# Cross attentions in units of four key tiles, and expert weights split ahead, in a two-layer decoder on one core

**Profile.** The page is one execution under the profiler, slowest core; times in us unless marked ns, Lnnn a source line. Parts: engine busy times, 40 slices in busy tenths (PEclk is TensorE's granted clock), DMA queues, the critical chain, the costliest instruction groups (busy, mean ns, idle before and its releaser), DMA issues. The chain is left out here.

```text
span 759.6 us, 14820 instructions
## 1 busy us (share of the span) xinstructions
PE 639.3 (84%) x5564; PEld 470.3 (62%) x5564; DVE 607.7 (80%) x1230; ACT 445.8 (59%) x714; POOL 327.6 (43%) x362
## 2 busy tenths in 40 slices
PE   2686989999999266789999869899999978698993
PEld 1475779999988133223333247799999875565663
DVE  4875799999993849898886156999999947899997
ACT  1626679788874014146667617788888735265551
POOL 2581716555587610121112310165555868165631
PEclk9869999999999559799999989999999996799997
DMA  7200000000000000000000000000000003011000
GB/s 245 72 1 2 1 1 2 3 1 2 1 2 1 0 1 0 0 1 1 1 1 1 1 1 1 1 2 2 2 2 2 1 4 104 9 29 56 28 0 28
DMA packets 9369, 11.64 MB, mean 15 GB/s; under 512 B 972, under 2 KB 7256, under 8 KB 9304
## 3 DMA queue, kind: packets, MB, share of 16 engines
q1 hardware_dynamic: 9160, 10.78, 4.7%
q10 hardware_dynamic: 144, 0.01, 0.0%
HBM read 10.26 MB, written 0.52 MB: 14 GB/s over the span
## 5 line engine op out<-in xcount | busy, mean ns | idle before, releaser
L841 ACT ACTIVATE BIG<-BIG,PBIAS 128x512 f32<-128x512 f32 x208 | 141.7, 708 | 28.3 <-DVE BIG L910 28.0
L870 DVE TENSOR_TENSOR RM<-PS,RM 128x512 f32<-128x512 f32 x192 | 128.1, 677 | 14.5 <-ACT BIG L849 10.9
L849 ACT ACTIVATE BIG<-PS 128x512 f32<-128x512 f32 x208 | 120.8, 582 | 23.1 <-PE PS L777 15.8
L910 DVE TENSOR_TENSOR BIG<-BIG,PS 128x512 f32<-128x512 f32 x200 | 131.0, 676 | 0.0
L761 POOL CAST BIG<-BIG 128x512 f16<-128x512 f32 x96 | 58.6, 611 | 137.0 <-ACT BIG L841 133.2
L763 POOL TENSOR_TENSOR BIG<-BIG 128x512 f16<-128x512 f32 x96 | 111.8, 1164 | 7.7
L775 PE MATMUL PS<-QH,CT 128*128 128x256 f16 (+1 forms) x408 | 112.0, 274 | 1.6 <-PEq L645 1.0
L776 PE MATMUL PS<-QL,CT 128*128 128x256 f16 (+1 forms) x408 | 112.0, 275 | 0.0
L777 PE MATMUL PS<-QH,CT 128*128 128x256 f16 (+1 forms) x408 | 111.9, 274 | 0.0
L805 PE MATMUL PS<-VN,BIG 128*128 128x129 f32 x832 | 111.9, 277 | 0.0
L1273 ACT ACTIVATE BIG<-PS 128x1024 f32<-128x1024 f32 (+3 forms) x96 | 73.3, 812 | 64.2 <-PE PS L1219 64.2
(11 more groups left out here) (233 smaller groups left out, 1217.7 us busy)
## 6 DMA issues: line engine op xcount, KB each, us to landing
BIG<-in_L_ffn_W SPq DMA_DIRECT2D x16, 256.0 KB, 3.1
VN<-in_ctx SPq DMA_DIRECT2D x1, 3200.0 KB
SQUARES<-in_squares SPq DMA_DIRECT2D x1, 960.0 KB, 5.3
ROWS_ALL<-in_rows SPq DMA_DIRECT2D x1, 576.0 KB, 6.4
X<-in_x SPq DMA_DIRECT2D x1, 512.0 KB, 4.4
SQUARES<-in_squares SPq DMA_DIRECT2D x1, 512.0 KB, 5.1
out<-X SPq DMA_DIRECT2D x2, 256.0 KB, 2.4
BF_ALL<-in_bf_squares SPq DMA_DIRECT2D x1, 96.0 KB, 5.1
```

The source lines that it names most:

```text
L841: act.activation(slot(b), slot(b), ACT.Exp, bias=PBIAS[0:rows_of(chunk(b)[1]), :]).then_inc(s_pr, 1)
L849: act.activation(slot(b), score_bank(b), ACT.Copy).then_inc(s_scc, 1)
L870: dve.tensor_tensor(r, score_bank(b), r, ALU.max).then_inc(s_ring, 1)
L910: dve.tensor_tensor(s2, s2, m.unsqueeze(1).broadcast_to([P, 2, QW]), ALU.subtract).then_inc(s_sub, 1)
```

**Old kernel.**

| | before |
|---|---|
| time, median of 3 runs | 761.99 us (760.98 to 762.07) |
| the profiled execution's own time / span | 761.32 us / 759.6 us |
| busy, share of the span: TensorE, VectorE | 84%, 80% |
| busy: ScalarE, GpSimd | 59%, 43% |
| granted TensorE clock, mean | 0.927 of full speed |
| maximum and subtraction over 128x512 (L870, L910) | 128.1 us and 131.0 us |
| probabilities split on GpSimd (L761, L763) | 58.6 us and 111.8 us |
| weights split on GpSimd (L1436, L1440, L1442) | 17.8, 20.1 and 19.3 us |

**Reference program.**

```python
# both layers: q from x (1024 x 128), k and v from ctx (6404 x 128), one head
scores = jnp.einsum('bqd,bkd->bqk', q, k)
attn = jax.nn.softmax(scores, axis=-1)
x = jnp.einsum('bqk,bkd->bqd', attn, v)
...
# layer 1, at the end: 8 experts, 128 -> 512 -> 128, two of them kept per token
probs = jax.nn.softmax(flat @ gate_W, axis=-1)
topk_w, topk_idx = jax.lax.top_k(probs, TOP_K)
...
out = 0.5 * jax.nn.gelu(flat @ shared_W + shared_b, approximate=False)
for e in range(n_exp):
    h = jax.nn.gelu(flat @ W1[e] + b1[e], approximate=False)
    out = out + combine[:, e:e + 1] * (h @ W2[e] + b2[e])
```

**Patch.** A unit of the cross attention is now four key tiles in two banks (13 units per chunk, the last with two tiles and the tail), in a ring of 20 slots of 1024 columns with a lag of 18 units. The subtraction and the exponential are one operation of 1024 columns, as is the maximum once the lead is over; ScalarE's copy stays one operation per bank. The maxima are turned in a bank of their own. 9 of the 12 whole units, 36 of 50 tiles, use f16 parts. In the tail ScalarE makes 5 of the high parts and VectorE 2 of the low parts. GpSimd splits four experts' weights at the start of the second attention and two more between its units, each expert into a home of its own, and the last two at the start of the expert stage. The high part of the weights is a copy instead of a product, and the expert loops are written out. One clearing of key rows on GpSimd moves by one stage.

```diff
...
+            "cross_probs_high_by_scalar", "cross_probs_low_by_vector"))
         ROWSET = sb("ROWSET", [P, 3, HPG])
         ROWSUM = sb("ROWSUM", [P, 3])
         ROWKIND = sb("ROWKIND", [P, 3])
@@ -679,29 +681,34 @@
                     dve.wait_ge(s_cb, n + 1)
...
 
-        SCORE_BANKS = 4
         MAX_BANK, OUT_BANK = (4, 5), (6, 7)
-        BLOCKS = KT // 2 + 1
+        WIDE = 2 * HALF
+        BLOCKS = KT // 4 + 1
         ALL = QCHUNKS * BLOCKS
-        LAG = 38
-        TURN_AT, DIAGONALS_AT, SPREAD_AT = 3, 4, 6
-        SLOTS = LAG + 3
-        HIGHS = 4
-        HIGH = BIG[:, SLOTS * HALF:SLOTS * HALF + HIGHS * HALF // 2].bitcast(F16).rearrange("p (s q) -> p s q", s=HIGHS)
-        SPLIT = range(1, BLOCKS - 1, 2)
-        VN16 = VN[:, :, :].bitcast(F16)
-        VP = VN16.rearrange("p t (k d) -> p t k d", k=2)
+        LAG = 18
+        SHIFT_AHEAD, EXP_AHEAD = 3, 2
+        TURN_AT, SPREAD_AT = 1, 2
+        SLOTS = LAG + 2
+        HIGHS = 3
+        HIGH = BIG[:, SLOTS * WIDE:SLOTS * WIDE + HIGHS * HALF].bitcast(F16).rearrange("p (s q) -> p s q", s=HIGHS)
+        AFTER_RINGS = SLOTS * WIDE + HIGHS * HALF
+        SPLIT = [j for j in range(BLOCKS - 1) if j % 4]
+        VP = VN[:, :, :].bitcast(F16).rearrange("p t (k d) -> p t k d", k=2)
+        FIRST_ON_PARTS = 17700 // WIDE
+        LAST_SPLITS = [b for b in range(ALL - LAG + EXP_AHEAD, ALL) if b % BLOCKS in SPLIT]
+        HIGH_BY_ACT = LAST_SPLITS[1::2]
+        LOW_BY_DVE = LAST_SPLITS[3::4]
 
         def split_values(pool):
 
             for k in range(2):
-                for i in range(2):
-                    own = slice(2 + i, 4 * len(SPLIT), 4)
+                for t in range(0, 4 * (BLOCKS - 1), 16):
+                    own = slice(t + 4, t + 16)
                     pool.tensor_copy(VP[:, own, k, 0:P], CN16[:, k, own, :]).then_inc(s_vsplit, 1)
-            for i in range(2):
-                pool.memset(VP[:, 2 + i:4 * len(SPLIT):4, 0, P:P + 1], 1.0).then_inc(s_vsplit, 1)
...
-        def attend(finish, meanwhile=None):
+            for t in range(0, 4 * (BLOCKS - 1), 16):
+                pool.memset(VP[:, t + 4:t + 16, 0, P:P + 1], 1.0).then_inc(s_vsplit, 1)
+
+        def attend(finish, meanwhile=None, loads=None, between=None):
 
 
             n = xc["n"]
@@ -709,6 +716,9 @@
 
             def chunk(b):
                 return b // BLOCKS, b % BLOCKS
+
+            def has_tail(b):
+                return chunk(b)[1] == BLOCKS - 1
 
             def is_split(b):
                 return chunk(b)[1] in SPLIT
@@ -717,35 +727,58 @@
                 c, j = chunk(b)
                 return (n * QCHUNKS + c) * len(SPLIT) + len([m for m in SPLIT if m < j])
 
+            def in_slot(b, first, width, rows=P):
+                at = (b % SLOTS) * WIDE + first
+                return BIG[0:rows, at:at + width]
+
...
+            def wait_high_free(eng, b):
+                m = splits_before(b) - HIGHS
+                if m >= n * QCHUNKS * len(SPLIT):
+                    last = max(a for a in range(b) if is_split(a) and splits_before(a) == m)
+                    eng.wait_ge(s_pv, base + last + 1)
+
             def parts_of(b):
-                low = BIG[:, (b % SLOTS) * HALF:(b % SLOTS) * HALF + HALF // 2].bitcast(F16)
-                return HIGH[:, splits_before(b) % HIGHS, :], low
-
...
+                    block.sync(loads)
+
                 @block.gpsimd
                 def _(pool):
                     if meanwhile is not None:
@@ -753,29 +786,31 @@
                     for b in range(ALL):
                         if is_split(b):
                             high, low = parts_of(b)
-                            m = splits_before(b)
-                            if b >= HIGHS * 2:
-                                last = max(a for a in range(b) if is_split(a) and splits_before(a) == m - HIGHS)
-                                pool.wait_ge(s_pv, base + last + 1)
                             pool.wait_ge(s_pr, base + b + 1)
-                            pool.tensor_copy(high, slot(b)).then_inc(s_ph, 1)
-                            pool.wait_ge(s_ph, m + 1)
-                            pool.tensor_tensor(low, slot(b), high, ALU.subtract).then_inc(s_pl, 1)
+                            if b not in HIGH_BY_ACT:
+                                wait_high_free(pool, b)
+                                pool.tensor_copy(high, in_slot(b, 0, WIDE)).then_inc(s_ph, 1)
+                            if b not in LOW_BY_DVE:
+                                wait_high(pool, b)
+                                pool.tensor_tensor(low, in_slot(b, 0, WIDE), high, ALU.subtract).then_inc(s_pl, 1)
+                        elif between is not None:
+                            between(pool, b)
 
                 @block.tensor
                 def _(pe):
                     def score(b):
                         c, j = chunk(b)
                         qs = slice(c * QW, (c + 1) * QW)
-                        if item_of(b) - (base + n * QCHUNKS) >= SCORE_BANKS:
-                            pe.wait_ge(s_ring, item_of(b) - SCORE_BANKS + 1)
-                        for k in range(1 if j == BLOCKS - 1 else 2):
-                            keys = slice((2 * j + k) * P, min((2 * j + k + 1) * P, CTX))
-                            o = PS[0:rows_of(j), bank_of(item_of(b)), k * QW:(k + 1) * QW]
+                        for k, key, rows in tiles(b):
+                            if b >= 2 and k % 2 == 0:
+                                pe.wait_ge(s_ring, banks_before(b - 2) + k // 2 + 1)
+                            keys = slice(key, key + rows)
+                            o = in_banks(b, k * QW, QW, rows)
                             pe.matmul(o, CTH[:, keys], QH[:, qs], start=True, stop=False)
                             pe.matmul(o, CTH[:, keys], QL[:, qs], start=False, stop=False)
                             mm = pe.matmul(o, CTL[:, keys], QH[:, qs], start=False, stop=True)
-                        mm.then_inc(s_sc, 1)
+                            if k % 2 == 1 or rows != P:
+                                mm.then_inc(s_sc, 1)
 
...
                         c, j = chunk(b)
@@ -783,54 +818,52 @@
                             pe.wait_ge(s_fin, n * QCHUNKS + c - 1)
                         if is_split(b):
                             high, low = parts_of(b)
-                            pe.wait_ge(s_ph, splits_before(b) + 1)
-                            pe.wait_ge(s_pl, splits_before(b) + 1)
-                            for k in range(2):
-                                v = VP[:, 2 * j + k, :, :]
-                                for t in range(QT):
-                                    own = slice(k * QW + t * P, k * QW + (t + 1) * P)
-                                    o = PS[:, OUT_BANK[c % 2], t * QW:t * QW + P + 1]
+                            wait_high(pe, b)
+                            wait_low(pe, b)
+                        else:
+                            pe.wait_ge(s_pr, base + b + 1)
+                        for k, key, rows in tiles(b):
+                            for t in range(QT):
+                                o = PS[:, OUT_BANK[c % 2], t * QW:t * QW + P + 1]
+                                at = k * QW + t * P
+                                if is_split(b):
+                                    v = VP[:, key // P, :, :]
+                                    own = slice(at, at + P)
                                     pe.matmul(o, high[:, own], v[:, 0, 0:P + 1], start=False, stop=False,
                                               skip_group_check=True)
                                     pe.matmul(o[:, 0:P], high[:, own], v[:, 1, 0:P], start=False, stop=False,
                                               skip_group_check=True)
                                     mm = pe.matmul(o, low[:, own], v[:, 0, 0:P + 1], start=False, stop=False,
                                                    skip_group_check=True)
-                            mm.then_inc(s_pv, 1)
-                            return
-                        pe.wait_ge(s_pr, base + b + 1)
-                        for k in range(1 if j == BLOCKS - 1 else 2):
-                            v = VTAIL[:, 0:P + 1] if j == BLOCKS - 1 else VN[:, 2 * j + k, 0:P + 1]
-                            for t in range(QT):
-                                mm = pe.matmul(PS[:, OUT_BANK[c % 2], t * QW:t * QW + P + 1],
-                                               slot(b)[:, k * QW + t * P:k * QW + (t + 1) * P], v,
-                                               start=(j == 0 and k == 0 and t == 0), stop=(j == BLOCKS - 1),
-                                               skip_group_check=True)
+                                else:
+                                    v = VN[:, key // P, 0:P + 1] if rows == P else VTAIL[:, 0:P + 1]
+                                    mm = pe.matmul(o, in_slot(b, at, P, rows), v, start=(key == 0 and t == 0),
```

(192 more changed lines are left out.)

80 lines of the change are left out of this document (29 added, 51 removed).

**After the run.** The edit cost 1.0% of the run time.

The kernel after takes 769.86 us (median of 4 runs, 767.69 to 771.99) against 762.03 us for the one before (760.98 to 762.79): a ratio of 1.0104, with a 95% interval of 1.0073 to 1.0134. It is slower by 7.8 us, where 29 us of gain were forecast.

A forecast was written before the change was run, and what follows sets the result against it. VectorE and TensorE were taken as both nearly full in the steady part, GpSimd as pacing the tail. Attentions -22, early splits +4, expert stage -13: 762 - 22 + 4 - 13 = 731 us; predicted 733 us, range 719 to 751.

The forecast's parts named there:

- Some 3 us per query chunk: Steady part of the attentions: wide VectorE operations save about 0.25 us per unit of four tiles, some 3 us per chunk.
- 2.5 us from f16 parts: Steady part: twelve more tiles per chunk in f16 parts save TensorE about 0.2 us each, 2.5 us per chunk.
- 8 us per attention: Steady part: 3 us per chunk taken over the two to three steady chunks, 8 us in all for an attention.
- The lead stays as it is: Start of each attention, before the first value product: the lead of scores does not change.
- The tail becomes shorter by 3 us: End of each attention, after the last scores: about 3 us shorter, ScalarE and VectorE taking part of GpSimd's splits.
- Early splits delay the second attention by 4 us: Second attention: six experts' weights load GpSimd with about 6 us each; the two between units delay it, +4 us.
- The expert stage gains 13 us: Expert stage: -10 us in the loop, where TensorE then sets the pace, and -3 us in the gate's chain.
- The other side: Attentions: wide splits fill 32 of 37 us of GpSimd, TensorE waits in every group, 775 us; slower had chance 0.04.

The follow-up runs named there:

- the experts' part alone: The kernel before with early splits, the homes and the written-out expert loops only, two experts split between units; 755.49 us, ratio 0.9927.
- halves: The kernel after with GpSimd's casts and subtractions of the probabilities in two operations of 512 columns each; 767.59 us, ratio 1.0097.
- the turn first: The kernel after with VectorE's reduction of the turned maxima and the diagonals ahead of the same step's shift; 765.75 us, ratio 1.0052.
- 6 of 12 units: The kernel after with 6 instead of 9 whole units in f16 parts: 764.92 us; with halves and the turn first too: 753.35 us.

**Why the prediction was wrong.**

The main cause of the measured slowdown: with the experts' part alone the kernel took 755.49 us, 6 us less than before; the rest of the change brought it to 769.86 us. The rearranged attentions cost some 16 us of stage time, and 11.0 us of that lie in the steady parts, in a new wait of TensorE before the spread of the maxima (TensorE turns a chunk's maxima, VectorE reduces them over a short chain of small operations, and TensorE spreads the result over the partitions). GpSimd's subtraction over 1024 columns runs for 2.1 us in one piece and holds up a tiny VectorE addition with both inputs in SBUF (0.42 us before, 2.09 us after), and TensorE would come to the spread 2.9 us after the turn, where it came 4.45 us after it before. It waits 2.0 us there, in one case 4.5 us, and at three of these four steady gaps the granted clock fell, for a cost of about 3.7 us each in the first attention. By TensorE's busy times the steady parts' 11.0 us are 8.5 us more of standing and 5.0 us of lower clock, less 2.5 us of work. With GpSimd's operations in halves and VectorE's chain one operation earlier the waits before the steady spreads went, but for one of 0.24 us, and the steady parts fell by 11.4 us, to the length they had before.

- **"Some 3 us per query chunk" from wide VectorE operations and 2.5 us from f16 parts, of which 3 us per chunk were taken, 8 us per attention.** This is the step that failed, with the wait at the spread, which the forecast put at nothing. The size of one operation was right (1.21 us for 1024 columns against 1.35 for two of 512). But VectorE's saving should not have been counted: TensorE was busy for 95.3 of 96.3 us of the steady part before, VectorE for 90.1, so TensorE set the pace. And f16 parts save 0.1 us per tile there, not 0.2. The term was read off the tail, where a pair in f32 took 1.10 us; in the steady part of the same trace it took 0.90 us (from 141.33 to 142.23), against 0.69 for a pair in f16 parts:

```profile
141.33 1.06 PE L805 MATMUL PS<-VN,BIG 128*128 128x129 f32 x8
142.23 0.27 PE L775 MATMUL PS<-QH,CT 128*128 128x256 f16 x1
```

  In the tail the pair's 1.10 us (619.10 to 620.20) hold a wait: the f16 product behind it starts 0.14 us after GpSimd has ended the subtraction that it needs.

```profile
618.90 1.16 POOL L763 TENSOR_TENSOR BIG<-BIG 128x512 f16<-128x512 f32 x1
```

  What the step gave is half of the forecast. In the kernels with the waits made shorter TensorE was busy for 94.0 to 94.6 us of the first steady part, against 95.3 before, though two more pairs fall into it, at about 1.45 us each: some 4 us less for the same work, about 1 us less in the stage. With wide operations and as few f16 units as before it was busy for 97.0 us, so about 3 of the 4 us come from the f16 parts. In the kernel as it was changed, 3.0 us more of standing and 3.0 us of lower clock came on top, and the first steady part grew by 4.7 us.
- **The lead stays as it is.** It grew by 0.9 us in the first attention, and by 1.3 us in the second beyond what the early splits cost: three wide units of shifts now come before the first value, where there were four narrow ones, and TensorE waits 1.38 and 0.89 us for maxima in the first lead. That the width is the reason was read off the order of the work and not tried.
- **The tail becomes shorter by 3 us, since ScalarE and VectorE take over part of the splits.** It grew by 1.8 us in the first attention and by 1.5 us in the second beyond what the early splits cost. GpSimd sets the pace there, as the forecast said of the kernel before, but 9 of 12 units give it half as much again to split, and the help of the two engines doesn't make up for that: TensorE waits 4.9 us for splits in the first tail, where it waited 1.3 before. With GpSimd's operations in halves and the turn first, going back to 6 of 12 units took the tails from 41.6 and 44.1 to 33.8 and 37.8 us. The last spread lies in the tail too, and TensorE waits 1.5 us there, from 0.6 to 6.1 us in the other kernels, as VectorE's chain happens to meet GpSimd.
- **Early splits delay the second attention by 4 us.** With the experts' part alone they cost 7.2 us: 3.8 in the tail and 3.4 in the lead, where no cost had been forecast. The tail has one wait of 3.44 us for a split, the delay that the forecast meant. In the lead VectorE's joins of the maxima took 1.44 and 2.00 us beside GpSimd instead of 0.69 and 0.42, so that TensorE waited 2.84 us instead of 0.52; the lower clock behind it is the likely rest of the 3.4 us.
- **The expert stage gains 13 us.** It gained 13.1 us with that part alone and 13.7 us with all. The mechanism was right too: with that part alone the first of an expert's products was added 3.2 us earlier in the stage (3 were forecast), and the loop from there to the end was 9.9 us shorter (10 were forecast). How much of the loop's gain comes from the loops being written out was not tried alone. VectorE's two subtractions take 1.28 us, as in these rows of the kernel after, once GpSimd is done with its weights:

```profile
670.43 1.28 DVE L1741 TENSOR_TENSOR BIG<-BIG 128x512 f16<-128x512 f32 x2
...
674.74 1.28 DVE L1741 TENSOR_TENSOR BIG<-BIG 128x512 f16<-128x512 f32 x2
```

- **The other side: GpSimd's wide splits make TensorE wait in every group, 775 us.** Near in time, and the right engine, but another mechanism. In the steady parts of the kernel after TensorE never waited for a split; GpSimd's length of one operation did the harm, through a VectorE operation of two columns. The same conflict had been read in the expert stage (1.28 us alone, 3.88 beside GpSimd), and it was not looked for in the attention, where the change made GpSimd's operations twice as long.

- **Not in the sum: the moved clearing.** It took 3.0 us out of the stretch between the attentions (eight operations of VectorE in 2.36 us instead of 5.32), which kept the miss from being larger.

Even with GpSimd's operations in halves, the turn first and 6 of 12 units in f16 parts, the attentions are hardly shorter than before: 161.8 against 162.6 us for the first, 167.9 us for the second against 168.1 with the experts' part alone. The gain of that kernel (753.35 us) is the expert stage's and the moved clearing's.

**What to carry to other kernels.**

Before making GpSimd's operations longer, list VectorE's operations with both inputs in SBUF that lie on a short chain between two engines: each can now take as long as the longest GpSimd operation, however small it is. When units become coarser, count the distance between producer and consumer in time and in engine order again; one unit of slack was less than the held-up chain needed here. Take a term's price from the stage in which it will act, and count a saving only on the engine that sets that stage's pace.

**What the runs showed of the hardware.**

- A 128x2 addition on VectorE with both inputs in SBUF took 0.16 us alone and 2.09 us when it met a GpSimd subtraction of 2.13 us. The two diagonals, each a product with one tensor and a scalar per partition from SBUF, took 0.48 us alone and 2.24 us beside such a subtraction. VectorE operations with an operand in PSUM were never longer beside GpSimd (1.21 us).
- GpSimd's own operations lengthen by a little in such meetings: a cast of 1024 columns took 1.50 us beside VectorE's join of the maxima, 1.04 us alone.
- Eight normalizing operations of VectorE (128x128, f32) took 5.32 us beside a GpSimd memset and 2.36 us without.
- In the kernel after, the granted clock fell to 1.2 GHz at three of four steady TensorE gaps of 2.0 to 4.5 us: behind the two of 1.99 us, in the last 2 us of the one of 4.48 us and on behind it, and not behind one of 1.98 us (at 532 us). In the kernel with 6 of 12 units alone it stayed at 1.00 behind a gap of 3.35 us, so the length of the gap alone doesn't tell. Behind the gaps of 1.2 to 1.5 us in the first attention's steady part, in the kernels with halves or with the turn first, it stayed at 1.00.
